# State-space scan: the sums of all late steps on TensorE, and silu's table loaded ahead of the experts

## The diff under test

Pool's additions for steps 40 to 47 are gone. It adds up to step 39 and no further; TensorE takes that partial sum of the third group and the products of steps 40 to 47 into bank 1 by matmuls with the identity, and then those of steps 48 to 63 into bank 0. ScalarE copies bank 1 to SBUF behind step 52 and bank 0 at the end. The load of silu's table moves from the head of the expert block to the place behind the copies of the experts' input; in the slots that experts follow, what ScalarE does behind the slot's fourth scan step (a decay by Exp and a copy of the state) comes behind the experts.

```diff
             def weighted(j):
                 g, n = j // NS, j % NS
                 pool.wait_ge(scan_done, j + 1)
-                if g < NG - 1:
+                if j < EARLY:
                     if n >= 3:
                         pool.wait_ge(y_added, (NS - 1) * g + n - 2)
                     dst = group_T(g) if n == 0 else hc_of(j)
                 else:
-                    if n >= RS:
-                        pool.wait_ge(yacc_done, n - RS + 1)
-                    else:
-                        pool.wait_ge(y_added, (NS - 1) * g)
+                    if j - EARLY >= RS:
+                        pool.wait_ge(yacc_done, j - EARLY - RS + 1)
                     dst = hc_of(j)
...
-                if n == NS - 1:
+                if n == NS - 1 or j == EARLY - 1:
                     y_add(j)
...
-            for j in range(EARLY, (NG - 1) * NS):
-                scan_step(j)
-            for j in range((NG - 1) * NS, NSTEP):
+            for j in range(EARLY, NSTEP):
                 weighted(j)
...
-            for n in range(NS):
-                pe.wait_ge(hc_done, (NG - 1) * NS + n + 1)
-                pe.matmul(bank[0][:], ident[:], hc_of((NG - 1) * NS + n), start=(n == 0), stop=(n == NS - 1),
-                          skip_group_check=True).then_inc(yacc_done, 1)
+            pe.wait_ge(y_added, EARLY - (NG - 2) - 1)
+            pe.matmul(bank[1][:], ident[:], group_T(NG - 2), start=True, stop=False, skip_group_check=True)
+            for j in range(EARLY, NSTEP):
+                n = j % NS
+                pe.wait_ge(hc_done, j + 1)
+                pe.matmul(bank[NG - 1 - j // NS][:], ident[:], hc_of(j), start=(j // NS == NG - 1 and n == 0),
+                          stop=(n == NS - 1), skip_group_check=True).then_inc(yacc_done, 1)

             def tail_in(g):
-                if g < NG - 1:
+                if g < NG - 2:
                     pe.wait_ge(y_added, (NS - 1) * (g + 1))
-                else:
-                    pe.wait_ge(yT_ready, 1)
...
-            pe.wait_ge(yT_ready, 1)
+            pe.wait_ge(yT_ready, 2)
...
-                behind(3)
+                if s not in EXPERTS_AFTER:
+                    behind(3)
...
                 act.activation(group_T(g), bank[MISC][:], ACT.Copy).then_inc(moeT_ready, 1)
+                act.preload_act_table(ACT.Silu)
 
             def expert_group(g):
-                act.preload_act_table(ACT.Silu)
...
                     expert_group(EXPERTS_AFTER[s])
+
+                    for j in STEPS.get(s, [])[3:]:
+                        behind_scan(j)
...
+            def y_out(g):
+                act.wait_ge(yacc_done, NS * (g + 1) - EARLY)
+                act.activation(group_T(g), bank[NG - 1 - g][:], ACT.Copy).then_inc(yT_ready, 1)
+
             for j in range((NG - 1) * NS, NSTEP):
                 behind_scan(j)
-            act.wait_ge(yacc_done, NS)
-            act.activation(group_T(NG - 1), bank[0][:], ACT.Copy).then_inc(yT_ready, 1)
+                if j % NS == RS:
+                    y_out(NG - 2)
+            y_out(NG - 1)
```

## The computation

```python
def _ffn(x, w1, w2, w3):
    return jax.nn.silu(x @ w1.T) * (x @ w3.T) @ w2.T

def step(h, inp):                       # the selective scan, over the tokens
    d_t, x_t, b_t, c_t = inp
    decay = jnp.exp(d_t[:, :, None] * A)
    h = h * decay + (d_t * x_t)[:, :, None] * b_t[:, None, :]
    y = jnp.einsum('bdn,bn->bd', h, c_t)
    return (h, y)
```

## Where the time went without the edit

| what | value |
|---|---|
| median of 3 runs | 753.73 us (753.55 to 758.53) |
| the profiled execution's own time | 758.03 us |
| its span | 756.3 us |
| PE busy | 633.6 us, 84% |
| DVE busy | 469.8 us, 62% |
| ACT busy | 315.8 us, 42% |
| POOL busy | 306.3 us, 40% |
| mean granted TensorE clock | 0.927 |

### One profiled run, no edit

One profiled execution on the slowest core, in us unless ns is written; L12 is line 12 of the kernel. 1 busy time (PEld: TensorE's weight loads), 2 busy tenths in 40 slices (PEclk: granted clock), 3 DMA queues, 4 the chain that ended last, 5 costly groups with the idle time before them and its releaser, 6 DMA issues. The chain is left out here.

```text
span 756.3 us, 16269 instructions
## 1 busy us (share of the span) xinstructions
PE 633.6 (84%) x6464; PEld 533.4 (71%) x6464; DVE 469.8 (62%) x1107; ACT 315.8 (42%) x622; POOL 306.3 (40%) x285
## 2 busy tenths in 40 slices
PE   5999998999999999989999998993897226544994
PEld 4898996888798888958987887883786011333773
DVE  6447434556366665566666658475456888466886
ACT  2543344223555632364556224653322533453451
POOL 3021222001168730075777004677000899231773
PEclk9999999999999999989999999998799559755998
DMA  9300000000334410022544000445300265001000
GB/s 320 112 16 16 13 6 16 1 1 15 89 100 112 115 56 1 1 55 94 119 118 116 13 1 18 108 106 140 137 1 1 44 228 176 1 0 56 1 29 29
DMA packets 34927, 48.77 MB, mean 64 GB/s; under 512 B 3746, under 2 KB 16420, under 8 KB 34468
## 3 DMA queue, kind: packets, MB, share of 16 engines
q1 hardware_dynamic: 34852, 47.73, 22.1%
HBM read 42.21 MB, written 1.31 MB: 58 GB/s over the span
## 5 line engine op out<-in xcount | busy, mean ns | idle before, releaser
L1212 ACT ACTIVATE arena<-bank 128x512 f32<-128x512 f32 x222 | 123.9, 594 | 106.4 <-PE bank L776 48.6
L1283 ACT ACTIVATE arena<-bank 128x512 f32<-128x512 f32 x80 | 47.6, 597 | 126.9 <-PE bank L988 126.1
L1610 DVE TENSOR_TENSOR arena<-bank,arena 128x512 f32<-128x512 f32 x80 | 55.1, 691 | 70.9 <-ACT arena L1283 70.9
L1630 DVE TENSOR_TENSOR arena<-bank,mask 128x512 f32<-128x512 f32 x128 | 79.4, 682 | 19.5 <-PE bank L833 12.7
L585 POOL TENSOR_TENSOR r_rstd<-r_var,neg_half 128x4 f32<-128x4 f32 x12 | 12.8, 1069 | 171.2 <-DVE r_var L1438 170.8
L967 PEld LDWEIGHTS bank<-w2T,arena 128*128 128x128 f32 x640 | 76.9, 191 | 2.8
L967 PE MATMUL bank<-w2T,arena 128*128 128x128 f32 x640 | 77.2, 275 | 0.0
L986 PE MATMUL bank<-arena_r,weights_r 128*128 128x512 f32 x160 | 67.5, 422 | 8.7 <-POOL weights_r L596 3.8
L1640 DVE TENSOR_TENSOR arena<-bank,arena 128x512 f32<-128x512 f32 x28 | 19.4, 692 | 84.5 <-PE bank L790 84.4
L1158 ACT ACTIVATE bank<-delta,negA 128x512 f32<-128x512 f32 x64 | 43.9, 689 | 52.8 <-DVE weights L1494 30.7
L626 POOL TENSOR_TENSOR hc<-hs,bc_ring 128x512 f32<-128x512 f32 x37 | 47.3, 1277 | 41.6 <-DVE hs L1494 41.6
(11 more groups left out here) (202 smaller groups left out, 1363.4 us busy)
## 6 DMA issues: line engine op xcount, KB each, us to landing
bc_ring<-bc_rows SPq DMA_DIRECT2D x40, 512.0 KB, 4.9
arena<-bc_rows SPq DMA_DIRECT2D x24, 512.0 KB, 6.8
arena<-arena SPq DMA_DIRECT2D x32, 128.0 KB, 4.9
x<-x_dram SPq DMA_DIRECT2D x4, 256.0 KB, 7.5
weights<-w1T_dram SPq DMA_DIRECT2D x1, 1024.0 KB, 5.9
weights<-w3T_dram SPq DMA_DIRECT2D x1, 1024.0 KB, 8.2
w2T<-w2T_dram SPq DMA_DIRECT2D x1, 1024.0 KB, 10.3
arena<-W_dram SPq DMA_DIRECT2D x4, 256.0 KB, 2.8
```

Of the source, the lines that this page charges most:

```text
L1212: act.activation(dst, bank[bank_of(job)][:], ACT.Copy).then_inc(drained[bank_of(job)], 1)
L1283: act.activation(sil[:, m, :], bank[2 * m][:], ACT.Silu).then_inc(sil_ready, 1)
L1610: dve.tensor_tensor(hid[:, i % 2, m, :], bank[2 * m + 1][:], sil[:, m, :], ALU.mult)\
L1630: dve.tensor_tensor(dst, bank[bank_of(job)][:], mask[:], ALU.mult)\
```

## Expected

One engine's queue was taken to set the pace in two stretches, all gain on the path to the end: 753.7 - 3.8 (late scan steps) - 1.8 (silu table) = 748.1 us, range 745.2 to 751.2.

## Measured

Change in run time: -0.76%.

| what | before | after |
|---|---|---|
| median (lowest to highest), 6 runs each | 755.07 us (753.55 to 758.53) | 750.08 us (747.96 to 751.03) |
| ratio of the times, 95% interval | | 0.9924 [0.9897, 0.9952] |
| profiled execution: time, span | 758.03, 756.3 us | 750.02, 748.2 us |
| mean granted TensorE clock | 0.927 | 0.934 |

With three more runs the median of before went from 753.73 to 755.07 us; the kernel before is the one with the wider spread. The medians differ by 5.0 us, the ratio makes it 5.7 us of 755.07, and the two profiled spans differ by 8.1 us, so 8.1 is not what the change gave. One of the 19 runs of the kernel before that stand beside the first four experiments was slow (1289.38 us) and is left out of their ratios.

What follows compares the result with a forecast made beforehand.

Steps and rivals of the forecast that it cites:

- the late steps: Late scan steps: without Pool's eight additions VectorE paces the last group at 1.78 us a step; gain together 3.8 us.
- The 2.8 us for the end of Pool's last product: Last group of scan steps: Pool's last product ends near 639.8 us, 2.8 us earlier, behind VectorE's last scan.
- The start of the last group: Ahead of step 48: VectorE's two products run nearer to 0.7 than 1.6 us, about 1 us more gained.
- The silu table: Second and third expert groups: decay and 1.28 us table load before silu leave TensorE's way; gain 2 x 0.9 = 1.8 us.
- The other side: Late sums: TensorE at half clock after idling, two passes 2.4 us a step; about 758 us; slower by over 1%: 0.03.

Runs made afterwards that it cites:

- the first four experiments: Against the kernel before: late sums alone, 0.9912; ScalarE's order alone, 0.9978; whole change with table load at old place, 0.9903; whole change with Pool's additions as idle work, 0.9962.

## Looking back

### Why the prediction was right, and what it missed

**The main cause.** The kernel got faster mainly because Pool's queue in the late scan steps lost eight additions. With the sums on TensorE alone, and ScalarE as before, the ratio to before was 0.9912 [0.9878, 0.9945] on one chip and 0.9945 [0.9923, 0.9967] on another, where the whole change had 0.9922 [0.9895, 0.9949]. With ScalarE's new order alone it was 0.9978 [0.9961, 0.9995]. With the eight additions put back as work that nobody reads, and the sums still on TensorE, the late stretch (from VectorE's first late product to the copy of the last sum) went back from 55.5 to 60.1 us, against 60.25 before.

**Who sets the pace.** The forecast was that Pool, busy without a gap, held the late steps back, and that VectorE would pace them at 1.78 us a step once the additions were gone. Right: after the change VectorE's scans follow each other at 1.78 us (605.58, 607.36 us), and Pool waits 0.15 us for nearly each of them.

**The size of that gain.** Forecast 3.8 us, measured 4.7. The 2.8 us for the end of Pool's last product was measured as 3.4 once the earlier start is taken off: the forecast counted all steps of the group at 1.78 us, but the last two scans have no product of VectorE between them and follow each other at 1.2. The start of the last group came 1.4 us sooner and not 1. Of the two products ahead of it that took 1.64 and 1.66 us beside a busy Pool, one still takes 1.64 and the other 0.69; the wait for its broadcast also ends sooner.

**The silu table.** The forecast was that in the second and the third expert block ScalarE does a decay and the 1.28 us table load before the first silu, that TensorE stands 0.88 us for it, and that moving both out of the way gives 1.8 us. Measured: each block became 1.1 us shorter, 2.2 together. The forecast did not part the two, and only one had to move: with the load put back at its old place and only the decay and the state copy left behind the experts, the blocks stayed at 47.8 us, as with the whole change (48.9 before). The load then began right behind the slot's last copy and ended 0.6 us before the first bank was full, in a gap of ScalarE where it cost nothing. Before the change the two stood in a row: the decay waited 1.44 us for its scan, the state copy ended at 270.93 us, and the load ran on to 272.22. The load moved without the decay was not run. An estimate from these rows: silu would have begun near 270.95 us, 0.3 us later than the 270.64 after the change, less than TensorE's gap; so either move alone may have closed it.

The Trainium skill, "ScalarE: Activation LUTs", section "What ACT_TABLE_LOAD costs", gives about 1283 ns for a load and 1380 ns for a drain beside it. The 1283 ns agree with the 1.28 us here. The second figure isn't seen as a wait of its own: before the change the load stood at 270.94 us, right behind an instruction that ended at 270.93, and silu began at 272.24, 0.02 us behind its end. Page and trace differ in this, and here the trace decides: the switch took 1.28 us.

**What the forecast left out.** It put all of its gain on the path to the end. In fact 1.0 us came back: 0.5 us in the slot behind the third expert block, 0.3 in the last block and 0.2 in the tail. The 0.5 us go with a fall of TensorE's clock to 1.2 GHz for 3.4 us in that slot, in all five profiles with ScalarE's new order and in one of three without it. What costs the other 0.5 us was not tested.

The forecast also left out how much single executions differ. In the slot behind the second expert block TensorE's clock stood at 1.2 GHz for 6.8 us in the profile of before, and that cost 2.2 us: the slot took 32.35 us, and 30.14 in an execution with the same order up to there but no fall. It is most of why the profiled spans differ by 8.1 us and the medians by 5.0. Without it the spans would differ by 5.9 us, which is the 4.7 and 2.2 us of the two parts less the 1.0 us that came back.

The Trainium skill, "TensorE: Matmul & The Clock Gate", section "Part 1: The HAM clock gate", says that the same kernel shows differing amounts of slow matmuls from run to run, by the phase of the gate when the kernel starts. That the amount differs is seen here too: with the sums alone the slot took 30.14 us in one profile and 32.39 us in the other. That the phase decides it no run here shows.

**The other side.** The way to a slower kernel was that TensorE, slow after an idle stretch, would hold up the products. It did so at first, which the forecast did not price: Pool waited 6.14 us until TensorE had finished the last group's input products, the partial sum and the first product's sum. The order of TensorE's queue had part in it (the second input product waited for ScalarE until 593.88 us), and so had the clock, granted at 0.50 from 590 to 598 us. Pool's eight products were forecast to be done 22.4 us behind VectorE's first late product (606 less 583.61) and took 25.1. But Pool did its next four in 5.91 us, and was done at 605.09, ahead of the scan of step 48 at 605.58. From 598 to 602 us the clock was 0.93, from 602 to 606 it was 1.00, and a pass took 0.59 us at the median, two of them less than the scans' 1.78 us. From 608.5 to 612.5 it fell once more, to 0.57, and six passes took 4.70 us, but no product of Pool waited for them. The long wait cost nothing in the end.

**The total.** 748.1 us was forecast from a median of three runs, 753.73 us; with six that median was 755.07, and the kernel after took 750.08. The gain forecast was 5.6 us; it was 5.0 between the medians and 5.7 by the ratio 0.9924. That closeness is in part luck: the late steps were put 0.9 us too low, the blocks 0.4 us too low, and 1.0 us came back that the forecast didn't have.

**Open.** Whether ScalarE's new order pays on top of the sums in total time. Side by side the whole change was 1.7 us under the sums alone, but the intervals overlap. And whether the new order keeps the clock from falling behind the second block: it fell in two of the three profiles without the order and in none of the five with it, too few to tell from chance.

### What to carry to other kernels

When an engine works without a gap over a long stretch, look at the engine that it follows: its own period (here 1.78 us a scan) tells how far the first can be relieved before the gain ends. A chain of additions can go to an idle TensorE as matmuls with the identity, even with a partial sum from elsewhere as the first term. When two things in a row make a function late, as the decay and the table load did here, see whether moving one is enough: the other may then fit into the wait.

### What the runs showed of the hardware

- A product or an addition of Pool with two inputs in SBUF (128x512, f32) takes 1.26 us while VectorE scans or waits and 1.62 to 1.82 us beside VectorE's products; VectorE's product takes 0.66 us alone and up to 1.66 us beside a busy Pool. In the stretch paced by VectorE, its products stayed at 0.68 us and Pool's grew to 1.62.
- The same kernel may lose 2.2 us in one execution to a clock that falls for 6.8 us and lose nothing in the next, in a slot where TensorE waits about 3 us in two pieces (32.39 and 30.14 us for the slot, with the sums alone on TensorE).
- Executions differ by 2 us ahead of the first slot's result (its copy at 41.3 to 41.4 or at 43.3 to 43.8 us). What decides it wasn't looked into.
